# Tail of a four-layer graph network: which engine takes the statistics, biases and last roots of tiles 46 and 47

## Chip, cores and metric

One Trainium2 chip, eight cores, one program on all of them; each core works on an eighth of the graphs (16 graphs of 64 nodes, 384 features) and nothing is exchanged. The metric is the device time of the slowest core in microseconds.

## What is computed

Four graph layers one after the other, each with a residual and a layer norm, all in fp32:

```python
x = _layernorm(x + _L0_gnn_ref(x, adj, ...))   # two DiGCN layers
x = _layernorm(x + _L1_gnn_ref(x, adj, adj, ...))   # attention, 12 heads
x = _layernorm(x + _L2_gnn_ref(x, adj, ...))   # attention with a mask
x = _layernorm(x + _L3_gnn_ref(x, adj, ...))   # two relational layers
```

The tail of the kernel is the second layer of the last of them (temper is the root of 384):

```python
u = u_left * adj_tri + u_left * diag_mask + u_right * swapaxes(adj_tri, 1, 2)
delta_exp_u = exp(u) * adj
attention = delta_exp_u / (sum(delta_exp_u, axis=2) + 1e-10)
h_lin = h @ W_lin.T + b_lin
ctx = attention @ h_lin
h = relu((ctx - mean(ctx)) / (std(ctx, ddof=1) + 1e-3) * ln_a + ln_b)
# and around all of it: x = layernorm(x + h), with 1e-5 added to the variance
```

## The kernel before

**Tiles and stages.** Two graphs make one tile of 128 rows (tokens) and 384 columns, so a core has 8 tiles. Each of the six layers (two DiGCN, two attention, two relational) passes over the 8 tiles; the passes are numbered through, so tile numbers run from 0 to 47 and LAST is 47. The last pass is 40 to 47, and its outputs 44 to 47 are what the tail makes. The stages are software pipelines: over_steps (L364) walks through steps, and in each step every engine does its fixed part for the tiles that stand at different stages. The last two steps are written out by hand, in a function end(s) for each engine. All order is that of the program on each engine; every dependence between engines is a semaphore, wrapped in Count (L179), whose upto(n) is the value that tile n reaches. An engine's instructions run in order, so a wait holds everything behind it.

**Products.** TensorE makes fp32 products of W_lin and the tile from three fp32r products (L529): high by high, high by low, low by high. The context (L592 to L618) is one fp32 product (two matmul records each) of the transposed attention delta_t and the tile's lin_values (h_lin). It waits for the transposed attention, which ScalarE copies out of PSUM in two halves (take_delta_t, L1085), and for the linear values with their bias. For tile 46 ScalarE copies them from PSUM (keep_lin, L995) and GpSimd adds the bias (add_bias, L1792); for tile 47 VectorE does both in one addition (keep_lin of VectorE, L1519) and counts last_lin_kept. Tile 47 has PSUM banks of its own for context and linear values.

**Normalisation of the context.** VectorE takes mean and variance (ctx_statistics, L1214, a bn_stats; ctx_aggregate, L1218, a bn_aggr), GpSimd turns them into a factor (ctx_scale, L1671): the variance to the power 0.5, times the root of 384/383, plus denom (the guard of the sum times 1e-3), to the power -1. VectorE centres and multiplies by ln_a (centre, L1224), and multiplies by the factor and adds ln_b (scale_and_offset, L1243). Attention is not divided by its sum: the factor carries that. For tile 47 GpSimd makes the root only, and VectorE the sum and the reciprocal (scale_of_last, L1231).

**Output.** residual (L1255) takes the relu and adds the layer's input, z_statistics and z_aggregate (L1263, L1267) give mean and variance of that, GpSimd makes scale and shift (z_scale, L1656: add 1e-5, power -0.5, product with minus the mean), ScalarE writes the output (finish, L921). For tile 47 VectorE writes it itself (finish_last, L1273), from mean and scale, beside ScalarE's work on 46. SyncE stores the outputs in the order 44, 45, 46, 47 (L510 to L513), each once its semaphore is there, and last waits for all stores.

**The last step.** VectorE's order is L1541 to L1566: masks and guards of 46 and 47, the rest of output 45, the bias of 47, statistics of contexts 46 and 47, centring of both, then scale, residual and statistics of both interleaved. GpSimd's (L1817 to L1822): bias of 46, scale of output 45, scales of contexts 46 and 47, scales of outputs 46 and 47. ScalarE's (L1109 to L1116): exponentials of both, linear values of 46, attention copy of 46, output 44, attention copy of 47, outputs 45 and 46. TensorE's: scores and linear products of both, the two transpositions (transpose_delta, L583), contexts 46 and 47.

## Time and profile before

| | |
|---|---|
| median of 3 runs | 373.43 us (373.29 to 373.51) |
| the profiled execution's own time | 373.06 us |
| its span (slowest core, core 0) | 371.3 us |
| spans of the other cores | 369.7 to 371.2 us |
| busy: TensorE, VectorE, ScalarE, GpSimd | 354.3, 269.0, 210.3, 206.8 us |

The span runs from the first to the last instruction on a core; the execution's own time has the start and the end around it too. Busy time is a sum over the span and says nothing of the order. Rows of a timeline give the start, the duration, the engine, the line in the kernel (L...), the operation, output and inputs with their shapes, and in brackets how long the engine sat idle before and what ended that. Two neighbouring rows may overlap by up to 0.1 us, since an engine begins an instruction before the last one has left it.

### The profile page before, as it was taken

Reading aid. Unit: us, or ns where it says so; the run is one execution under the profiler, and the core shown is the slowest. Engines: PE = TensorE matmul, PEld = TensorE weight load, DVE = VectorE, ACT = ScalarE, POOL = GpSimd, SP = SyncE. Lnnn points to the kernel's source line nnn. Section 1 sums busy time; section 2 is a strip of 40 time slices with the busy share of each in tenths; the row PEclk is TensorE's granted clock in tenths of the full one; section 3 lists DMA queues with packets and bytes.
Section 4 is the critical chain, followed back from the end, with each engine's and each line's share of the span. In section 5 each row is a group of like instructions: output and inputs, shape, how many; then the busy total and the mean of one; then the engine's idle time right before and its main releaser. Section 6 shows DMA issues by size and latency. Waiting matters only on the chain.

```text
span 371.3 us, 9348 instructions; the slowest of 8 cores (369.7 to 371.3 us)
## 1 busy us (share of the span) xinstructions
PE 354.3 (95%) x3206; PEld 318.7 (86%) x3206; DVE 269.0 (72%) x742; ACT 210.3 (57%) x462; POOL 206.8 (56%) x394
## 2 busy tenths in 40 slices
PE   6899999999999999999999999999999999999970
PEld 3887798898988999999999999999899898998950
DVE  2549789998997977888876795665465664566785
ACT  4655767666665374655566757655655536345340
POOL 7045636447677362444455666677573553656763
PEclk9899999999999999999999999999999999999995
DMA  7890423301202113113121311433221000010111
GB/s 179 199 291 9 116 69 91 113 7 49 68 9 68 28 31 102 29 48 90 27 77 27 91 29 37 107 93 94 70 66 24 10 9 14 9 36 31 34 51 60
DMA packets 21120, 24.05 MB, mean 65 GB/s; under 512 B 11344, under 2 KB 18000, under 8 KB 21072
## 3 DMA queue, kind: packets, MB, share of 16 engines
q1 hardware_dynamic: 21072, 23.44, 24.1%
q8 instruction: 26, 0.43, 0.5%
q14 instruction: 22, 0.18, 0.2%
HBM read 18.62 MB, written 1.57 MB: 54 GB/s over the span
## 4 chain that ended last, share of the span: by engine, by line
PE 86%; DVE 4%; POOL 3%; issue 3%; DMA 2%; ACT 1%; SPq 0%; POOLq 0%; DVEq 0%; ACTq 0%
PE bank L529 61%; PE bank L563 4%; PE bank L760 4%; PE bank L743 4%; PE bank L612 3%; PE bank L715 3%; PE bank L831 3%; PE bank L616 3%; DMA w_raw<-in_weights 2%; PE bank L628 1%; PE bank L589 1%; PE bank L776 1%; DVE stats L1216 1%; POOL attn_work L1707 1%; DMA edges<-in_adj 0%
## 5 line engine op out<-in xcount | busy, mean ns | idle before, releaser
L529 PE MATMUL bank<-w_hi,xt_hi 128*128 128x384 f32 x240 | 87.2, 363 | 1.8 <-DVE w_lo L1168 1.7
L529 PE MATMUL bank<-xt_hi,w_hi 128*128 128x256 f32 x288 | 83.1, 289 | 0.1
L529 PE MATMUL bank<-w_hi,xt_lo 128*128 128x384 f32 x240 | 81.1, 338 | 0.0
L529 PE MATMUL bank<-w_lo,xt_hi 128*128 128x384 f32 x240 | 81.1, 338 | 0.0
L529 PE MATMUL bank<-xt_lo,w_hi 128*128 128x256 f32 x288 | 79.9, 277 | 0.0
L529 PE MATMUL bank<-xt_hi,w_lo 128*128 128x256 f32 x288 | 79.8, 277 | 0.0
L529 PEld LDWEIGHTS bank<-xt_hi,w_hi 128*128 128x128 f32 x288 | 54.1, 188 | 3.1 <-issue 2.7
L1707 POOL TENSOR_TENSOR attn_work<-attn_work,vec 128x384 f32<-128x384 f32 x32 | 33.0, 1053 | 42.7 <-ACT attn_work L953 42.7
L529 PEld LDWEIGHTS bank<-xt_lo,w_hi 128*128 128x128 f32 x288 | 54.2, 188 | 0.0
L529 PEld LDWEIGHTS bank<-xt_hi,w_lo 128*128 128x128 f32 x288 | 54.1, 188 | 0.0
L529 PEld LDWEIGHTS bank<-w_hi,xt_hi 128*128 128x128 f32 x240 | 45.7, 190 | 5.0 <-issue 1.7
L1153 DVE TENSOR_TENSOR xt_lo<-bank,xt_hi 128x384 fp32r<-128x384 f32 x48 | 26.5, 552 | 31.1 <-ACT whole_inputs L890 19.7
L529 PEld LDWEIGHTS bank<-w_lo,xt_hi 128*128 128x128 f32 x240 | 45.8, 191 | 0.0
L529 PEld LDWEIGHTS bank<-w_hi,xt_lo 128*128 128x128 f32 x240 | 45.5, 189 | 0.0
L953 ACT ACTIVATE attn_work<-bank 64x384 f32<-64x384 f32 x64 | 31.0, 485 | 11.3 <-PE bank L529 8.9
L1760 POOL TENSOR_TENSOR attn_work<-attn_work,top 128x384 f32<-128x384 f32 x32 | 26.6, 831 | 19.4 <-DVE top L1440 17.3
L885 ACT ACTIVATE xt_hi<-bank 128x384 fp32r<-128x384 f32 x48 | 23.5, 492 | 22.1 <-PE bank L563 20.2
L1794 POOL TENSOR_TENSOR graph_work<-graph_work,vec 128x384 f32<-128x384 f32 x15 | 15.3, 1023 | 30.8 <-ACT graph_work L999 30.6
L1662 POOL TENSOR_SCALAR zln<-zmv 128x1 f32<-128x1 f32 x32 | 7.6, 238 | 42.9 <-DVE zmv L1271 41.8
L1017 ACT ACTIVATE attn_work<-attn_work 128x384 f32<-128x384 f32 x32 | 16.8, 526 | 22.4 <-POOL attn_work L1760 22.4
L925 ACT ACTIVATE normed<-z,zln 128x384 f32<-128x384 f32 x31 | 22.0, 711 | 10.8 <-POOL zln L1668 10.6
L1161 DVE TENSOR_TENSOR w_lo<-w_raw,w_hi 128x384 fp32r<-128x384 f32 x48 | 26.6, 576 | 0.0
(140 smaller groups left out, 765.2 us busy)
## 6 DMA issues: line engine op xcount, KB each, us to landing
w_raw<-in_weights SPq DMA_DIRECT2D x18, 576.0 KB, 4.4
v_in<-v_kept_tile SPq DMA_DIRECT2D x64, 49.5 KB, 2.0
vec<-in_vectors SPq DMA_DIRECT2D x6, 288.0 KB, 4.6
normed<-in_x SPq DMA_DIRECT2D x8, 192.0 KB, 6.1
edges<-in_adj SPq DMA_DIRECT2D x48, 32.0 KB, 1.8
out<-normed SPq DMA_DIRECT2D x8, 192.0 KB, 1.9
vec<-in_vectors SPq DMA_DIRECT2D x2, 480.0 KB, 6.8
vec<-in_vectors SPq DMA_DIRECT2D x4, 192.0 KB, 5.0
```

The costliest lines, as they stand in the source:

```text
L529: last = nc.tensor.matmul(outp, l(c), r(c), start=(c == 0 and k == 0), stop=(c == C - 1 and k == 2))
L563: last = nc.tensor.transpose(turned(n)[:, c * P:(c + 1) * P], source(n)[:, c * P:(c + 1) * P], ident[:, :])
L743: last = nc.tensor.matmul(bank[halves[g], a, c * P:(c + 1) * P], q_in[rows, buf, c, j, halves[g]], k_in[rows, buf, c, 2 * j + g].rearrange ...
L885: nc.scalar.activation(xt_hi[:, n % 4].rearrange("p c i -> p (c i)"), turned(n), ACT.Copy).then_inc(xt_hi_ready.sem, 1)
L925: nc.scalar.activation(target(n), z_of(n), ACT.Identity, bias=zln[:, n % 2, 2:3], scale=zln[:, n % 2, 1:2]).then_inc(fin_ready.sem, 1)
L953: last = nc.scalar.activation(values[to, n % 2, g * D:(g + 1) * D], bank[halves[g], side_bank(n, m), 0:D], ACT.Copy)
L1017: nc.scalar.activation(probs[:, 2 * first:2 * end], shifted[:, 2 * first:2 * end], ACT.Exp, scale=SCALE[n // PAIRS]).then_inc(probs_ready[ ...
L1153: nc.vector.tensor_tensor(xt_lo[:, n % 4].rearrange("p c i -> p (c i)"), turned(n), xt_hi[:, n % 4].rearrange("p c i -> p (c i)").bitcast( ...
L1161: nc.vector.tensor_tensor(w_lo[:, w, c], w_raw[:, m % RAW, c], w_hi[:, w, c].bitcast(fp32), ALU.subtract).then_inc(weights_lo, 1)
L1707: nc.gpsimd.tensor_tensor(both, both, vec[:, n // PAIRS % 2, g], ALU.add).then_inc(sides_kept[g].sem, 1)
L1760: nc.gpsimd.tensor_tensor(shifted[:, slots], scores[:, slots], top[:, n % 2, slots].unsqueeze(2).broadcast_to([P, count, N]), ALU.subtract ...
L1794: nc.gpsimd.tensor_tensor(lin_values[:, n % 2], lin_values[:, n % 2], vec[:, n // PAIRS % 2, 0], ALU.add).then_inc(lin_kept.sem, 1)
```

## The change

In the last step:

- **Biases.** The linear values of 46, like those of 47, are added to their bias by VectorE straight out of PSUM; ScalarE's copy and GpSimd's addition go. VectorE does 46 ahead of the scale of 45, and 47 behind the residual of 45; the statistics of output 45 follow behind both. The contexts on TensorE wait for last_lin_kept of 1 and 2.
- **Statistics of context 47.** ScalarE makes them: a copy to SBUF with a row sum, minus the mean, squares of the centred row with a row sum, the root. Ahead of that it calls a root of a constant once (load_roots), between the attention copies of 46 and 47. VectorE centres 47 from the copy in SBUF.
- **Roots.** The root for context 46 is ScalarE's, from VectorE's variance; sum and reciprocal for 46 and 47 are VectorE's. GpSimd's ctx_scale is called for neither.
- **Output 46.** Its statistics and root are ScalarE's (four operations), the reciprocal VectorE's, the shift one product on GpSimd; ScalarE writes it as before.
- **Output 47.** Statistics on VectorE as before, the root on ScalarE, the reciprocal on VectorE, which writes it as before.
- **Order.** ScalarE finishes output 44 behind both attention copies and 45 behind the root for context 47. SyncE's order of stores is unchanged.
- A column of 1e-5 is set by GpSimd in its preparation; a few columns and semaphores are new.

```diff
@@ -155,6 +155,11 @@
         hinv = sb("hinv", [P, 2, HEADS])
         hinv2 = sb("hinv2", [P, 2, HEADS])
         heads = sb("heads", [P, D])
+        late = sb("late", [P, 12])
+        eps = sb("eps", [P, 1])
+        CTX_SUM, CTX_NEG, CTX_SQUARES, CTX_ROOT, BEFORE_ROOT = (late[:, k:k + 1] for k in range(5))
+        Z_SUM, Z_NEG, Z_SQUARES, Z_ROOT, Z_FACTOR, Z_SHIFT, LAST_ROOT = (late[:, k:k + 1] for k in range(5, 12))
+        last_factor = sb("last_factor", [P, 1])
         ht_hi, ht_lo = inputs[:, 0:2], inputs[:, 2:4]
...
@@ -612,7 +639,7 @@
                         last = nc.tensor.matmul(bank[halves[g], ctx_bank(n), 0:D], delta2[:, b, halves[g]],
                                                 values[:, b, g * D:(g + 1) * D], start=True, stop=True)
                 else:
-                    pe.wait_ge(*((last_lin_kept, 1) if n == LAST else lin_kept.upto(n)))
+                    pe.wait_ge(*((last_lin_kept, n - LAST + 2) if n >= LAST - 1 else lin_kept.upto(n)))
                     last = nc.tensor.matmul(bank[:, rel_ctx_bank(n), 0:D], delta_t[:, b], lin_values[:, b],
                                             start=True, stop=True)
                 last.then_inc(ctx_ready.sem, 1)
@@ -1099,6 +1126,60 @@
                                          flat_bank[:, TWO_AT[m]:TWO_AT[m] + 2 * D], ACT.Copy
                                          ).then_inc(m_out[m].sem, 2)
+                scratch_of_roots = scores[:, 0:HEADS // 2].rearrange("p h j -> p (h j)")
+
+                def load_roots():
+
+                    act.wait_ge(k_rows_ready, 1)
+                    nc.scalar.activation(LAST_ROOT, eps[:, :], ACT.Sqrt).then_inc(roots_loaded, 1)
+
+                def last_context_statistics():
+
+                    act.wait_ge(*ctx_ready.upto(LAST))
+                    act.wait_ge(*z_summed.upto(2 * RUN - 1))
+                    nc.scalar.activation(heads[:, :], context_bank(LAST), ACT.Identity, accum_out=CTX_SUM
+                                         ).then_inc(last_ctx_sum, 1)
+                    act.wait_ge(last_ctx_sum, 1)
+                    nc.scalar.activation(CTX_NEG, CTX_SUM, ACT.Copy, scale=-1.0 / D).then_inc(last_ctx_mean, 1)
+                    act.wait_ge(*ctx_mean.upto(LAST - 1))
+                    nc.scalar.activation(BEFORE_ROOT, mv[:, (LAST - 1) % 2, 1:2], ACT.Sqrt, scale=float(D) / (D - 1)
+                                         ).then_inc(before_last_root, 1)
+                    act.wait_ge(last_ctx_mean, 1)
+                    nc.scalar.activation(scratch_of_roots, heads[:, :],
+                                         ACT.Square, bias=CTX_NEG,
+                                         accum_out=CTX_SQUARES).then_inc(last_ctx_squares, 1)
+                    act.wait_ge(last_ctx_squares, 1)
+                    nc.scalar.activation(CTX_ROOT, CTX_SQUARES, ACT.Sqrt, scale=1.0 / (D - 1)
+                                         ).then_inc(last_ctx_root, 1)
+
+                def late_z_statistics():
+
+                    n = LAST - 1
+                    act.wait_ge(*z_ready.upto(n))
+                    nc.scalar.activation(scratch_of_roots, z_of(n), ACT.Identity, accum_out=Z_SUM
+                                         ).then_inc(late_z_sum, 1)
+                    act.wait_ge(late_z_sum, 1)
+                    nc.scalar.activation(Z_NEG, Z_SUM, ACT.Copy, scale=-1.0 / D).then_inc(late_z_mean, 1)
+                    act.wait_ge(late_z_mean, 1)
+                    nc.scalar.activation(scratch_of_roots, z_of(n), ACT.Square, bias=Z_NEG, accum_out=Z_SQUARES
+                                         ).then_inc(late_z_squares, 1)
+                    act.wait_ge(late_z_squares, 1)
+                    nc.scalar.activation(Z_ROOT, Z_SQUARES, ACT.Sqrt, bias=eps[:, :], scale=1.0 / D
+                                         ).then_inc(late_z_root, 1)
+
+                def root_of_last_z():
+                    act.wait_ge(roots_loaded, 1)
+                    act.wait_ge(last_z_mean, 1)
+                    nc.scalar.activation(LAST_ROOT, zmv[:, LAST % 2, 1:2], ACT.Sqrt, bias=eps[:, :]
+                                         ).then_inc(last_z_root, 1)
+
+                def finish_late():
+                    n = LAST - 1
+                    act.wait_ge(late_z_shift, 1)
+                    act.wait_ge(late_z_factor, 1)
+                    nc.scalar.activation(target(n), z_of(n), ACT.Identity, bias=Z_SHIFT, scale=Z_FACTOR
+                                         ).then_inc(fin_ready.sem, 1)
+
                 def end(s):
                     if s == RUN + 1:
@@ -1108,12 +1189,15 @@
                     elif s == RUN + 2:
                         exponentials(LAST - 1)
                         exponentials(LAST)
-                        keep_lin(LAST - 1)
                         take_delta_t(LAST - 1)
+                        load_roots()
+                        take_delta_t(LAST)
                         finish(LAST - 3)
-                        take_delta_t(LAST)
+                        last_context_statistics()
                         finish(LAST - 2)
-                        finish(LAST - 1)
+                        late_z_statistics()
+                        root_of_last_z()
+                        finish_late()
                 def body(s, item):
                     if s > RUN:
...
@@ -1223,6 +1307,12 @@
             def centre(n):
+                if n == LAST:
+                    dve.wait_ge(last_ctx_mean, 1)
+                    nc.vector.scalar_tensor_tensor(out=y_of(n), in0=heads[:, :], scalar=CTX_NEG,
+                                                   in1=layer_vector(n, last_rows(n)[0]), op0=ALU.add,
+                                                   op1=ALU.mult).then_inc(centred.sem, 1)
+                    return
                 dve.wait_ge(*ctx_mean.upto(n))
                 nc.vector.scalar_tensor_tensor(out=y_of(n), in0=context(n), scalar=mv[:, n % 2, 0:1],
                                                in1=layer_vector(n, last_rows(n)[0]), op0=ALU.subtract,
@@ -1232,13 +1322,22 @@
                 b = LAST % 2
-                dve.wait_ge(*ln_root.upto(LAST))
+                dve.wait_ge(last_ctx_root, 1)
                 dve.wait_ge(*denom_ready.upto(LAST))
-                nc.vector.tensor_scalar(ln[:, b, 2:3], ln[:, b, 1:2], (float(D) / (D - 1)) ** 0.5, denom[:, b],
-                                        ALU.mult, ALU.add).then_inc(ln_sum.sem, 1)
-                dve.wait_ge(*ln_sum.upto(LAST))
+                nc.vector.tensor_tensor(ln[:, b, 2:3], CTX_ROOT, denom[:, b], ALU.add).then_inc(last_sum, 1)
+                dve.wait_ge(last_sum, 1)
                 nc.vector.reciprocal(ln[:, b, 6:7], ln[:, b, 2:3]).then_inc(last_scale, 1)
                 dve.wait_ge(last_scale, 1)
+
+            def scale_before_last():
+                n = LAST - 1
+                dve.wait_ge(before_last_root, 1)
+                dve.wait_ge(*denom_ready.upto(n))
+                nc.vector.tensor_tensor(ln[:, n % 2, 2:3], BEFORE_ROOT, denom[:, n % 2], ALU.add
+                                        ).then_inc(before_last_sum, 1)
+                dve.wait_ge(before_last_sum, 1)
+                nc.vector.reciprocal(ln[:, n % 2, 6:7], ln[:, n % 2, 2:3]).then_inc(before_last_scale, 1)
+                dve.wait_ge(before_last_scale, 1)
             def scale_and_offset(n):
                 dve.wait_ge(*centred.upto(n))
@@ -1246,6 +1345,8 @@
                     dve.wait_ge(*fin_ready.upto(n - 2))
                 if n == LAST:
                     scale_of_last()
+                elif n == LAST - 1:
+                    scale_before_last()
                 else:
                     dve.wait_ge(*ln_scale.upto(n))
                 nc.vector.scalar_tensor_tensor(out=y_of(n, done=True), in0=y_of(n), scalar=ln[:, n % 2, 6:7],
@@ -1270,10 +1371,25 @@
                     dve.wait_ge(*zln_shift.upto(n - 2))
                 nc.vector.bn_aggr(zmv[:, n % 2], zstats[:, n % 2]).then_inc(z_mean.sem, 1)
-            def finish_last(n):
-                dve.wait_ge(*zln_scale.upto(n))
-                dve.wait_ge(*z_mean.upto(n))
-                nc.vector.tensor_scalar(target(n), z_of(n), zmv[:, n % 2, 0:1], zln[:, n % 2, 1:2],
+            def last_z_statistics():
+                dve.wait_ge(*z_ready.upto(LAST))
+                nc.vector.bn_stats(zstats[:, LAST % 2], z_of(LAST)).then_inc(last_z_stats, 1)
+
+            def factor_of_late():
+                dve.wait_ge(late_z_root, 1)
+                nc.vector.reciprocal(Z_FACTOR, Z_ROOT).then_inc(late_z_factor, 1)
+
+            def last_z_aggregate():
+                dve.wait_ge(last_z_stats, 1)
+                dve.wait_ge(*zln_shift.upto(LAST - 2))
+                nc.vector.bn_aggr(zmv[:, LAST % 2], zstats[:, LAST % 2]).then_inc(last_z_mean, 1)
+
+            def finish_last():
+                dve.wait_ge(last_z_root, 1)
+                nc.vector.reciprocal(last_factor[:, :], LAST_ROOT).then_inc(last_z_factor, 1)
+                dve.wait_ge(last_z_factor, 1)
+                dve.wait_ge(last_z_mean, 1)
+                nc.vector.tensor_scalar(target(LAST), z_of(LAST), zmv[:, LAST % 2, 0:1], last_factor[:, :],
                                         ALU.subtract, ALU.mult).then_inc(last_ready, 1)
             def digcn_steps():
@@ -1544,26 +1660,24 @@
                         guard(LAST - 1)
                         mask(LAST)
                         guard(LAST)
+                        keep_lin(LAST - 1)
                         scale_and_offset(LAST - 2)
                         residual(LAST - 2)
+                        keep_lin(LAST)
                         z_statistics(LAST - 2)
                         z_aggregate(LAST - 2)
-                        keep_lin(LAST)
                         ctx_statistics(LAST - 1)
                         ctx_aggregate(LAST - 1)
-                        ctx_statistics(LAST)
-                        ctx_aggregate(LAST)
                         centre(LAST - 1)
                         centre(LAST)
                         scale_and_offset(LAST - 1)
                         residual(LAST - 1)
                         scale_and_offset(LAST)
-                        z_statistics(LAST - 1)
                         residual(LAST)
-                        z_aggregate(LAST - 1)
-                        z_statistics(LAST)
-                        z_aggregate(LAST)
-                        finish_last(LAST)
+                        last_z_statistics()
+                        factor_of_late()
+                        last_z_aggregate()
+                        finish_last()
                 def body(s, item):
                     layer_begins(2, s - 3)
...
@@ -1689,8 +1804,6 @@
                     pool.wait_ge(*ctx_mean.upto(n))
                     nc.gpsimd.tensor_tensor(at[1], var, plus_half[:, :], ALU.pow).then_inc(ln_root.sem, 1)
-                    if n == LAST:
-                        return
                     pool.wait_ge(*ln_root.upto(n))
                     pool.wait_ge(*denom_ready.upto(n))
                     nc.gpsimd.tensor_scalar(at[2], at[1], (float(D) / (D - 1)) ** 0.5, denom[:, b],
@@ -1814,12 +1927,10 @@
                         ctx_scale(LAST - 2)
                         z_scale(LAST - 3)
                     elif s == RUN + 2:
-                        add_bias(LAST - 1)
                         z_scale(LAST - 2)
-                        ctx_scale(LAST - 1)
-                        ctx_scale(LAST)
-                        z_scale(LAST - 1)
-                        z_scale(LAST)
+                        pool.wait_ge(late_z_factor, 1)
+                        pool.wait_ge(late_z_mean, 1)
+                        nc.gpsimd.tensor_tensor(Z_SHIFT, Z_NEG, Z_FACTOR, ALU.mult).then_inc(late_z_shift, 1)
                 def body(s, item):
                     layer_begins(2, s - 3)
```

## Rows read from the trace of the kernel before

**Rows 1.** Cores: span and mean granted TensorE clock.

```profile
core 0: 371.3 us, clock 0.984
```

**Rows 2.** Timeline, TensorE, tail: start us, us, line, operation, tiles, [idle before <-releaser].

```profile
356.99 0.27 PE L589 MATMUL bank<-ident,graph_work 128*128 128x128 f32 x1
...
358.49 0.34 PE L529 MATMUL bank<-w_hi,xt_lo 128*128 128x384 f32 x1
358.67 0.27 PE L589 MATMUL bank<-ident,graph_work 128*128 128x128 f32 x1
359.13 1.53 PE L616 MATMUL bank<-graph_work 128*128 128x384 f32 x4 [0.19 <-POOL graph_work L1794]
```

**Rows 3.** Chain of waits in order of time, tail: start us, us, what.

```profile
361.99 0.56 POOL ln L1699
...
367.54 0.57 POOL zln L1665
```

**Rows 4.** Timeline, VectorE, tail.

```profile
356.81 0.15 DVE L1199 TENSOR_SCALAR denom<-dsum 128x1 f32<-128x1 f32 x1
...
360.05 0.57 DVE L1216 BATCH_NORM_STATS2 stats<-bank 128x6 f32<-128x384 f32 x1 [0.62 <-PE bank L616]
...
361.41 1.11 DVE L1227 SCALAR_TENSOR_TENSOR y<-bank,mv,vec 128x384 f32<-128x384 f32 x2
362.64 0.62 DVE L1251 SCALAR_TENSOR_TENSOR y_b<-y,ln,vec 128x384 f32<-128x384 f32 x1
363.29 0.56 DVE L1260 SCALAR_TENSOR_TENSOR z<-y_b,normed 128x384 f32<-128x384 f32 x1
363.77 0.21 DVE L1237 TENSOR_SCALAR ln<-ln,denom 128x1 f32<-128x1 f32 x1
...
364.21 0.62 DVE L1251 SCALAR_TENSOR_TENSOR y_b<-y,ln,vec 128x384 f32<-128x384 f32 x1
364.74 0.55 DVE L1265 BATCH_NORM_STATS2 zstats<-z 128x6 f32<-128x384 f32 x1
...
366.38 0.18 DVE L1271 BATCH_NORM_AGGREGATE zmv<-zstats 128x2 f32<-128x6 f32 x1
368.14 0.48 DVE L1276 TENSOR_SCALAR normed<-whole_inputs,zmv,zln 128x384 f32<-128x384 f32 x1 [1.58 <-POOL zln L1665]
```

**Rows 5.** Timeline, GpSimd, tail.

```profile
366.89 0.27 POOL L1668 TENSOR_SCALAR zln<-zmv,zln 128x1 f32<-128x1 f32 x1
367.24 0.21 POOL L1662 TENSOR_SCALAR zln<-zmv 128x1 f32<-128x1 f32 x1
```

**Rows 6.** Timeline, SyncE's queue: three loads in a row, the last two stores.

```profile
16.68 1.38 SPq L419 DMA_DIRECT2D normed<-in_x  x3
...
367.92 1.06 SPq L513 DMA_DIRECT2D out<-normed  x2
```

**Rows 7.** Groups by form, ScalarE, whole run: busy us, mean ns, idle before.

```profile
L1017 ACT ACTIVATE attn_work<-attn_work 128x384 f32<-128x384 f32 x32 | 16.8, 526 | 22.4 <-POOL attn_work L1760 22.4
```

**Rows 8.** Timeline, ScalarE, tail.

```profile
357.19 0.49 ACT L999 ACTIVATE graph_work<-bank 128x384 f32<-128x384 f32 x1 [0.92 <-PE bank L529]
...
358.98 0.45 ACT L1090 ACTIVATE graph_work<-bank 64x64 f32<-64x64 f32 x2 [0.23 <-PE bank L589]
...
367.19 0.71 ACT L925 ACTIVATE normed<-z,zln 128x384 f32<-128x384 f32 x1 [6.14 <-POOL zln L1668]
```

**Rows 9.** Timeline, ScalarE, the first 10 us.

```profile
0.79 1.28 ACT L885 ACT_TABLE_LOAD   x1 [0.79 <-PEq L1892]
4.83 0.49 ACT L885 ACTIVATE xt_hi<-bank 128x384 fp32r<-128x384 f32 x1 [2.76 <-PE bank L563]
...
8.62 0.33 ACT L939 ACTIVATE graph_work<-graph_work,low 128x64 f32<-128x64 f32 x1
8.86 0.19 ACT L939 ACTIVATION_READ_ACCUMULATOR graph_work<-graph_work,low 128x1 f32 x1
```

**Rows 10.** Stretches, us, busy us by engine, clock, DMA share, GB/s: one store.

```profile
330.00:331.00 1.00, 1.00 (x11) 1.00 (x10) 0.72 (x3) 0.21 (x1) 0.81 (x3) 1.00 0.53 197
```

24 lines of the change are left out of this document (23 added, 1 removed).

## The prediction

> **What bounds the kernel now.** I read the cores first, then the chain of waits, then the tail engine by engine. Core 0 is the slowest, 371.3 us [rows 1]; ahead of the tail TensorE is busy nearly throughout. The change leaves that stream alone; it acts on what follows it. The last matmuls, the contexts of tiles 46 and 47, run from 359.13 to 360.66 [rows 2], so 10.6 us of the span have no TensorE work in them at all. In the chain of waits the reader is to see that this tail is one chain that alternates between VectorE and GpSimd [rows 3]: VectorE takes statistics, GpSimd raises one value per partition to a power (0.56 to 0.57 us each time), VectorE goes on. Between 360.05 and 366.56 VectorE is nearly always busy or just about to be [rows 4]. After that it sits idle for 1.58 us until GpSimd has finished the factor of output 47, because GpSimd first does output 46's scale and shift (to 367.16) and only then 47's, to 368.11 [rows 3, 4, 5]. The last product is written at 368.62, its store is issued at 368.64 (the two issues end at 367.92 + 1.06, the last takes 0.34) [rows 6], and the span ends 2.66 us later. So the end is set by VectorE's queue, by GpSimd's queue behind it, and by the last store.
>
> The sum is made against the profiled execution: 373.06 us, which is the span of 371.3 and 1.76 around it. The median of the runs is 373.43, that is 0.37 more; a difference found in the trace is taken off the median.
>
> **Prices on ScalarE.** A 128x384 function without a pointer operand takes 0.526 us (SBUF) [rows 7]; the finish with two pointer operands (scale and bias) takes 0.71 [rows 8], so a pointer costs (0.711 - 0.526)/2 = 0.09. A 128x64 one with one pointer takes 0.33 [rows 9], so 320 columns cost 0.711 - 0.09 - 0.33 = 0.29 and one column about 0.05 less than 64: a 128x1 operation is 0.2 us without a pointer and 0.29 with one. A sum over the row (accum_out) is a further instruction of 0.19 that starts 0.24 after a 0.33 one, so the sum is there 0.10 later than the product [rows 9]. Hence sum of context 47: 0.49 (a PSUM copy of that size is 0.49 [rows 8]) + 0.10; squares with a pointer 0.62 + 0.10; sum of output 46 0.53 + 0.10. What the trace does not show is ScalarE waiting for its own result. VectorE does so within 0.03 us (362.64 + 0.62 = 363.26, the residual that needs it at 363.29) [rows 4], GpSimd within 0.08 (366.89 + 0.27 = 367.16, next 367.24) [rows 5]. ScalarE answers TensorE within 0.04 (358.67 + 0.27 = 358.94, the copy at 358.98) [rows 2, 8]. I take 0.03, the nearest row, and keep 0.10 as the other end.
>
> **Part 1: biases on VectorE, context matmuls.** Before, ScalarE copied product 46 at 357.19 [rows 8] and GpSimd added the bias until 358.98; TensorE waited for it until 359.13 [rows 2]. Now VectorE adds it straight from PSUM: it is free at 356.96 [rows 4], starts with the product at 357.18 and ends at 357.74 (0.56, as for the residual, also two inputs of 384 [rows 4]). Scale and offset of 45 (0.62) and its residual (0.56) follow, 357.65 to 358.86, and the bias of 47 can start at 358.87, hardly later than its product allows (last matmul 358.49 + 0.34 = 358.83) [rows 2]. So that addition costs nothing here; it takes the place of idle time later. The statistics of output 45 (0.56 + 0.18) now follow at 359.33 and end at 360.10. Before, VectorE idled 0.62 us up to 360.05 [rows 4]; now it reaches the statistics of context 46 at 360.04. No gain and no loss up to there. ScalarE takes the transposed attention of 46 at 357.29 (transposed 356.99 + 0.27, and 0.45 for the copy) instead of after its copy of the product, until 357.74 [rows 2, 8], and context 46 starts right behind the transposition of 47, at about 358.75, and is done at 359.6. That is 0.4 us early and nothing uses it.
>
> **Part 2: the table of the square root.** The kernel loaded one table in its whole run, 1.28 us [rows 9]; the square root is not among its functions so far. The load and the first root stand between the two attention copies: 357.74 + 1.28 + 0.2 = 359.25, while the transposition of 47 is ready at 358.94 [rows 2]. So the copy of 47 begins 0.2 us later than its 358.98 of before and ends at about 359.67, and context 47 takes 359.72 to 360.55 (between 0.77, half of the four matmuls' 1.53, and 0.89, the time from the first of them until its result is used at 360.05; I take 0.83 [rows 2, 4]). That still is before its old end, 360.66, as it no longer queues behind 46. Below, the load could cost as little as nothing (if it is placed in idle time); above, the trace excludes only what exceeds 1.28 + 2.76 = 4.04 us, since ScalarE sat idle that long behind the load before its first use of it [rows 9]. I take the load's own 1.28.
>
> The Trainium skill, page "ScalarE: Activation LUTs", section "What ACT_TABLE_LOAD costs", has the same 1283 ns for the load but adds a drain of about 1380 ns, 2.66 us in all for a switch. The trace agrees with the first figure and shows nothing of the second; by the page the sum would be the case of rival B with 1.38 us more, 373.6 us as an estimate.
>
> **Part 3: statistics of context 47 on ScalarE.** ScalarE finishes 44 first (0.71, to 360.3), starts at 360.60, has the sum at 361.19, minus the mean at 361.42, the root for 46 at 361.52, the squares at 362.16, the root for 47 at 362.39. VectorE loses the statistics of 47 (0.68 in start times, half of the 1.36 from 360.05 to 361.41 for two tiles [rows 4]). It does those of 46 at 360.04, the aggregate at 360.64, the centring of 46 at 360.85, that of 47 at 361.46 (mean of 47 plus 0.03; it would be free at 361.38: 0.08 lost). Then, instead of waiting for GpSimd until 362.55 [rows 3], a 0.2 addition and a 0.16 reciprocal on VectorE (the pair takes 0.44 from 363.77 to 364.21 [rows 4]): 361.97 to 362.34, and scale and offset of 46 at 362.37, against 362.64 [rows 4]. Gain so far 0.27. GpSimd's three steps for 46 and the power of 47 go.
>
> **Part 4: output 46 on ScalarE.** From 362.37 on, VectorE keeps its old steps: residual of 46 + 0.65, sum of 47 + 0.48, scale and offset of 47 + 0.44 [rows 4], so 363.02, 363.50, 363.94; then residual of 47 at 364.59. The statistics of 46 (0.55 [rows 4]) and their aggregate are gone from it. Statistics of 47 run 365.17 to 365.73. ScalarE meanwhile finishes 45 (now behind the root of 47: 362.30 to 363.0, its store 2 us later than before, which nobody waits for) and takes 46: ready 363.58, sum 364.24, mean 364.47, squares 365.22, root 365.54. VectorE's reciprocal for it at 365.65 finds it with 0.1 to spare; the aggregate of 47, queued behind, ends at 365.98, against 366.56.
>
> **Part 5: last root and last stores.** Root on ScalarE 366.01 to 366.30, reciprocal to 366.49, product 366.52 to 367.00 (0.48 [rows 4]); it ended at 368.62. That step alone turns 1.58 us of waiting into 0.54. GpSimd's one product (0.27 [rows 5], 0.1 to start) gives the shift of 46 at 366.18, and ScalarE writes 46 from 366.21 to 366.92 (0.71 [rows 8]), against 367.90. Now both outputs are ready together, and SyncE stores 46 first: issues back to back are (1.38 - 0.43)/2 = 0.47 apart [rows 6]. So 46 is issued at 366.94 and 47 at 367.41, not at 367.02. The issue itself is 0.43 instead of 0.34 in such a series. The transfers: one store fills the DMA engines for 0.53 us [rows 10], so two at 0.47 collide for 0.06.
>
> **Sum.** 368.64 - 367.41 = 1.23, less 0.09, less 0.06: 1.1 us earlier. 373.06 - 1.1 = 371.96 for a profiled run, 373.43 - 1.1 = 372.3 for the median. The memset of the added constant and its wait (0.1 to 0.15) lie in GpSimd's preparation, ahead of a long idle time, and cost nothing.
>
> **Rivals.**
> A: ScalarE's dependent steps are dearer. With 0.10 per wait for its own result, the row sums counted in full (0.19) and 0.25 for a small operation, the mean of 47 comes at 361.66 (0.2 us lost instead of 0.08), and output 46's root 0.5 later, where VectorE waits for it with the aggregate of 47 queued behind. Gain 1.1 - 0.1 - 0.45 = about 0.5: 372.9 us. For it: no row shows such a chain on ScalarE. Against: its waits for other engines cost 0.03.
> B: the table switch costs more than its row. It sits ahead of the attention copy of 47, so every extra us moves context 47, its mean, and with them VectorE, whose centring of 47 stands ahead of all of 46. Up to 1.1 + 0.1 = 1.2 extra it eats the gain; beyond, the kernel is slower. At the bound of 4.04 it is 2.76 extra, so 1.6 us slower: 375.0. The case near its middle (1.4 extra) is 373.6. Against: the row of the load has its end at 1.28.
> C: the copies, squares and identities between the roots need the old table, so the engine switches to and fro, eight loads of 1.28, five of them on the path: 6.4 - 1.1 = 5.3 slower, 378.7. The one load in rows 9 serves the exponential and all of these functions, which says nothing of the root's table. The Trainium skill, "ScalarE: Activation LUTs", section "Table sets: the hidden batching unit", has the cheap functions in every set, which would exclude this.
> D: the change does only the last step well, as VectorE waits elsewhere (an instruction fetch, say): the 0.6 us from parts 3 and 4 stay away, and 1.04 - 0.4 for the store queue = 0.6 is left, 372.8.
>
> **How the numbers follow.** My forecast has a chance of 0.66 (372.3, own range 371.9 to 372.7), A 0.11, D 0.06, B 0.14 (0.10 near 373.6, 0.04 well beyond), C 0.03. A measurement can tell 0.2%, 0.75 us, so faster is under 372.68 and slower above 374.18. Faster: 0.66 and 0.02 of A and D. Same: the rest of A and D, and B's near case, 0.25. Slower: 0.07. The range 371.8 to 373.4 leaves out B, C and a little below.
>
> **What would show it.** Right: one further table load of 1.28 us and the root within 0.05 behind it; context 47 done by 360.6; scale and offset of 46 about 0.3 earlier; VectorE's last product starting 0.55 behind the last aggregate; the two last stores about 0.47 apart. Wrong: an idle stretch behind the table load (B), more table loads (C), VectorE waiting for ScalarE before the centring of 47 or the reciprocal of 46 (A), or stores further apart because 46 is late.

## The result, and the profile after

The changed kernel takes 371.77 us (median of 13 runs) and the kernel before, timed beside it, 373.29 us. The ratio is 0.9969, with a 95% interval of 0.9954 to 0.9984, so 1.2 us faster (0.6 to 1.7). I had forecast 1.1 us and 372.3; the 373.43 us from which I had taken 1.1 becomes 372.3 by this ratio, while the two medians of this series lie 1.5 us apart. Ratios here and below are formed from the fast runs alone, without those in which the cores of a die show a lower clock and the time is longer.

The profiled execution of the changed kernel took 373.3 us, more than the median. The cores say why (span of each core, mean granted TensorE clock):

```profile
core 0: 368.5 us, clock 0.992
core 1: 370.0 us, clock 0.993
core 2: 371.3 us, clock 0.985
...
core 6: 369.6 us, clock 0.993
```

Core 2 reaches the tail late. Its transposition of tile 47 starts at 359.23, while the other cores start it between 356.51 and 358.09. Before, that start lay between 357.03 and 358.67. The change does not touch what comes ahead of it, and it moves by 2 us from core to core. Spans are therefore a poor measure of this change. Everything below is counted from **T, the start of TensorE's last transposition** on the core in question. Counted so, the tail of one program agrees from core to core within 0.03 us up to the last product wherever GpSimd holds nobody up.

| from T, us | before, 8 cores | after, 8 cores |
|---|---|---|
| context 46 starts | 0.45 to 1.37 | 0.11 |
| context 47 ends | 1.98 to 2.90 | 2.03 |
| output 46 written | 9.21 to 10.14 | 8.36 to 8.37 |
| last product (output 47) ends | 9.93 to 10.86 | 8.47 to 8.49 |
| issue of the last store ends | 10.30 to 11.21 | 9.19 to 9.21 |
| span ends | 12.46 to 13.46 | 11.87 to 12.07 |

TensorE on core 2 of the changed kernel (start us, us, line, operation, tiles, idle before):

```profile
359.23 0.27 PE L616 MATMUL bank<-ident,graph_work 128*128 128x128 f32 x1
359.34 0.81 PE L643 MATMUL bank<-graph_work 128*128 128x384 f32 x2
360.35 0.91 PE L643 MATMUL bank<-graph_work 128*128 128x384 f32 x2 [0.20 <-ACT graph_work L1117]
```

Context 46 starts 0.11 after T; it stood at 0.46 in [rows 2]. Context 47 is now a row of its own. It waits for ScalarE's attention copy, which ends at T + 1.07.

ScalarE on the same core, from the attention copy of 46 to the writing of output 46:

```profile
357.86 0.45 ACT L1117 ACTIVATE graph_work<-bank 64x64 f32<-64x64 f32 x2 [1.02 <-PE bank L616]
358.33 1.28 ACT L1134 ACT_TABLE_LOAD   x1
359.62 0.20 ACT L1134 ACTIVATE late<-eps 128x1 f32<-128x1 f32 x1
359.85 0.45 ACT L1117 ACTIVATE graph_work<-bank 64x64 f32<-64x64 f32 x2
...
361.30 0.49 ACT L1140 ACTIVATE heads<-bank 128x384 f32<-128x384 f32 x1 [0.27 <-PE bank L643]
361.69 0.19 ACT L1140 ACTIVATION_READ_ACCUMULATOR heads<-bank 128x1 f32 x1
361.91 0.20 ACT L1143 ACTIVATE late<-late 128x1 f32<-128x1 f32 x1
362.02 0.19 ACT L1145 ACTIVATE late<-mv 128x1 f32<-128x1 f32 x1
...
362.89 0.20 ACT L1152 ACTIVATE late<-late 128x1 f32<-128x1 f32 x1
...
365.94 0.29 ACT L1167 ACTIVATE late<-late,eps 128x1 f32<-128x1 f32 x1
366.70 0.29 ACT L1173 ACTIVATE late<-zmv,eps 128x1 f32<-128x1 f32 x1 [0.47 <-DVE zmv L1385]
366.90 0.69 ACT L1180 ACTIVATE normed<-z,late 128x384 f32<-128x384 f32 x1
```

The second table load of the program takes 1.28 us, the same as the first [rows 9]; it begins 0.02 us behind the attention copy, and the root follows 0.01 us behind it. The sum of context 47 is a copy of 0.49 and an accumulator read of 0.19, and minus the mean starts 0.03 behind that read. The small operations take 0.20, with a pointer operand 0.29. All of these are the prices of the prediction.

VectorE, and then SyncE's queue, on the same core:

```profile
357.75 0.56 DVE L1639 TENSOR_TENSOR graph_work<-bank,vec 128x384 f32<-128x384 f32 x1 [0.23 <-PE bank L556]
...
360.59 0.53 DVE L1300 BATCH_NORM_STATS2 stats<-bank 128x6 f32<-128x384 f32 x1
...
362.15 0.62 DVE L1312 SCALAR_TENSOR_TENSOR y<-heads,late,vec 128x384 f32<-128x384 f32 x1 [0.15 <-ACT late L1143]
...
363.07 0.62 DVE L1352 SCALAR_TENSOR_TENSOR y_b<-y,ln,vec 128x384 f32<-128x384 f32 x1
...
364.58 0.62 DVE L1352 SCALAR_TENSOR_TENSOR y_b<-y,ln,vec 128x384 f32<-128x384 f32 x1
...
366.31 0.15 DVE L1380 RECIPROCAL late<-late 128x1 f32<-128x1 f32 x1
366.42 0.18 DVE L1385 BATCH_NORM_AGGREGATE zmv<-zstats 128x2 f32<-128x6 f32 x1
367.03 0.16 DVE L1389 RECIPROCAL last_factor<-late 128x1 f32<-128x1 f32 x1 [0.42 <-ACT late L1173]
367.23 0.48 DVE L1392 TENSOR_SCALAR normed<-whole_inputs,zmv,last_factor 128x384 f32<-128x384 f32 x1
```

```profile
367.62 0.81 SPq L540 DMA_DIRECT2D out<-normed  x2
```

The reader is to see five things. The bias of 46 comes straight from PSUM at 357.75. The centring of 47 waits 0.15 us for the mean. Scale and offset of 46 start at T + 3.84; on core 0 before, that was 362.64 - 358.67 = 3.97 [rows 2, 4]. The last reciprocal waits 0.42 for the root, where the last product used to wait 1.58 for GpSimd [rows 4]. The two stores are issued in one go, 0.81 us for both.

### The profile page after: what moved, and what is told of

It is laid out like the page before. It is cut to its first block, busy times and chain, and to the rows that moved or that the text cites. A ratio compares the mean times of both kernels' runs of the same rounds, so it can differ in the third digit from the quotient of the medians.

```text
span 371.3 us, 9351 instructions; the slowest of 8 cores (368.5 to 371.3 us)
## 1 busy us (share of the span) xinstructions
PE 354.6 (96%) x3206; PEld 319.1 (86%) x3206; DVE 268.8 (72%) x743; ACT 215.1 (58%) x477; POOL 201.8 (54%) x385
## 4 chain that ended last, share of the span: by engine, by line
PE 89%; DVE 3%; issue 2%; ACT 2%; DMA 2%; POOL 1%; SPq 0%; DVEq 0%; POOLq 0%; ACTq 0%
PE bank L556 63%; PE bank L590 4%; PE bank L787 4%; PE bank L770 4%; PE bank L858 3%; PE bank L639 3%; PE bank L742 3%; PE bank L643 3%; DMA w_raw<-in_weights 2%; PE bank L655 1%; PE bank L616 1%; PE bank L803 1%; POOL attn_work L1820 1%; DVE y_b L1352 0%; DVE bank L1291 0%
## 5 line engine op out<-in xcount | busy, mean ns | idle before, releaser
L1907 POOL TENSOR_TENSOR graph_work<-graph_work,vec 128x384 f32<-128x384 f32 x14 | 14.0, 1002 | 30.7 <-ACT graph_work L1026 30.7
L1125 ACT ACTIVATE m_kept<-bank 128x768 f32<-128x768 f32 x16 | 13.0, 813 | 21.3 <-PE bank L556 20.7
```

Source lines behind the costliest of these rows:

```text
L1907: nc.gpsimd.tensor_tensor(lin_values[:, n % 2], lin_values[:, n % 2], vec[:, n // PAIRS % 2, 0], ALU.add).then_inc(lin_kept.sem, 1)
```

## Experiments

Each changed one thing, except e12, which joins two. "Before" and "after" are the two kernels above. A ratio is that of the time to the kernel before, timed in the same series, with its 95% interval. The diffs are abridged: they show which steps moved, came or went.

### Bias alone (e1)

```diff
  # kernel before; GpSimd, ScalarE, VectorE, last step
- add_bias(LAST - 1)
- keep_lin(LAST - 1)            # ScalarE's copy
+ keep_lin(LAST - 1)            # VectorE, behind guard(LAST)
  scale_and_offset(LAST - 2)
  residual(LAST - 2)
+ keep_lin(LAST)
  z_statistics(LAST - 2)
  z_aggregate(LAST - 2)
- keep_lin(LAST)
```

> The kernel before with part 1 alone: biases of 46 and 47 on VectorE, statistics of output 45 behind both; all the rest as before. T is the start of the last transposition (tile 47). Theory: GpSimd's addition of the bias was late on some cores (the contexts of 46 and 47 began 0.46 us after T on core 0 but 0.97 on core 3 and 1.37 on core 7), and moving it makes all cores alike: contexts 46 at T + 0.1 everywhere. But the scale of output 45 now stands ahead of the scale of context 46 on GpSimd and comes 0.7 us later, so the cores end their last product at about T + 10.4 each (before: 9.93 to 10.86 by core); the time is 373.3, within 0.3. Rival, that part 1 is worth nothing and costs nothing: 9.93 to 10.86 by core as before.

Contexts start at T + 0.11 on all cores, the last product ends at T + 10.36 or 10.37 on seven cores (one at 10.65), and the time is 373.13 us against 373.18 (ratio 0.9985, 0.9967 to 1.0003). TensorE on core 7 of the kernel before shows what went:

```profile
357.54 0.27 PE L589 MATMUL bank<-ident,graph_work 128*128 128x128 f32 x1
358.91 1.53 PE L616 MATMUL bank<-graph_work 128*128 128x384 f32 x4 [1.09 <-POOL graph_work L1794]
```

There it waits 1.09 us for GpSimd's bias, where core 0 waited 0.19 [rows 2]. GpSimd on core 3 of e1 shows the price:

```profile
358.19 0.21 POOL L1662 TENSOR_SCALAR zln<-zmv 128x1 f32<-128x1 f32 x1 [2.80 <-DVE zmv L1270]
...
359.38 0.55 POOL L1691 TENSOR_TENSOR ln<-mv,plus_half 128x1 f32<-128x1 f32 x1
```

The scale of output 45 starts only at T + 1.53 and holds up the scale of context 46 until T + 2.72 (on core 0 before: T + 2.3). So part 1 alone evens the cores at a level 0.4 us above the best cores and 0.5 below the worst. I read from this that it pays only once GpSimd no longer makes the scale of the contexts; that is argued from the waits, not measured by itself.

### Without the store of output 46 (e2)

The store of output 46 is left out; its computation stays.

```diff
+ if n != LAST - 1:
      sp.dma_start(out_t[n % PAIRS], normed[:, n % PAIRS]).then_inc(stored, 16)
```

> The changed kernel without the store of output 46 (that output is left out, its computation stays). Theory: the two last stores, issued 0.4 us apart, share the DMA engines, and this costs 0.5 us beside the 0.3 us by which the second issue waits. The last product then still ends at T + 8.5, and from its end to the end of the span it is 2.7 us instead of 3.5; 0.8 us faster than the changed kernel. Rival, that the longer end (3.5) comes from something else than the store of 46: 3.2 to 3.5 stays.

Miss. The last product ends at T + 8.48, the one issue at T + 8.88, and the span at T + 11.72 to 11.88. From the product to the end it is 3.24 to 3.40 us, against 3.40 to 3.59 after: 0.1 to 0.2 less instead of 0.8. The median is 371.64 us. So the store of 46 is not what stretches the end; counted from the end of the last issue it is even longer here, 2.8 to 3.0 us against 2.7 to 2.9. Transfer by tenths of a microsecond on core 0 of e2 (columns: stretch, busy us by engine, TensorE's clock, DMA share of 16 engines, GB/s):

```profile
367.60:367.70 0.10, 0.00 (x0) 0.00 (x0) 0.00 (x0) 0.00 (x0) 0.00 (x0) 0.50 0.23 62
367.70:367.80 0.10, 0.00 (x0) 0.00 (x0) 0.00 (x0) 0.00 (x0) 0.00 (x0) 0.50 0.21 82
367.80:367.90 0.10, 0.00 (x0) 0.00 (x0) 0.00 (x0) 0.00 (x0) 0.00 (x0) 0.50 0.00 0
...
368.00:368.10 0.10, 0.00 (x0) 0.00 (x0) 0.00 (x0) 0.00 (x0) 0.00 (x0) 0.50 0.04 15
```

The store's packets are through at 367.7. Then come 8 KB that belong to an instruction queue (82 GB/s for 0.1 us; the DMA queues of that stretch list one such packet), and at 368.0 one last packet of 1.5 KB, a row of the store. On all cores this packet of the instruction queue begins at T + 10.0 to 10.2, and the last row is through at T + 10.4 to 10.6. From there to the end of the span another 1.3 us pass, against 0.7 to 1.0 in e11 below; why that is longer is open.

### The store of 46 issued by ScalarE (e3)

```diff
  # ScalarE, behind finish_late
+ act.wait_ge(*fin_ready.upto(n))
+ nc.scalar.dma_start(out_t[n % PAIRS], normed[:, n % PAIRS]).then_inc(stored, 16)
```

> The changed kernel with the store of output 46 issued by ScalarE, so that the store of 47 need not wait behind it on SyncE. Theory (the transfers share 16 DMA engines, 0.5 us of full use each, and the first cannot start before 46 is ready): no gain or under 0.15 us, the end of the span 3.3 to 3.5 us after the last product. Rival (the issue in series is what costs): 0.3 us faster.

A miss as well. SyncE's last issue ends at T + 8.84 instead of 9.20, yet the span ends at T + 12.25 to 12.35, 0.3 us later than after (372.52 us, ratio 0.9979, 0.9964 to 0.9994). From the last product it is 3.8 us, where 3.3 to 3.5 were expected, and from the end of SyncE's issue 3.4 to 3.5, against 2.7 to 2.9 after. An earlier issue is worth nothing here. An instruction packet begins at T + 10.4 to 10.5 in this kernel, and the last row is through at T + 11.1 to 11.3, as in after. Why the span then takes longer still to end is open.

### Without the early root (e4)

```diff
- load_roots()
- act.wait_ge(roots_loaded, 1)
```

> The changed kernel without the early root of a constant, so that the table is loaded right ahead of the first root that is needed, that for context 46, behind the mean of 47. Theory (a switch is the load's 1.28 us and nothing more, hidden in the changed kernel but for 0.2 us): that root is there 1.28 us later than before minus the 0.2, VectorE waits for it ahead of the scale of 46, 0.8 us slower than the changed kernel (last product at T + 9.3). Rival (a drain of 1.4 us more that the changed kernel happens to hide): 2.2 us slower, T + 10.7.

The last product ends at T + 9.22 instead of 8.48, so 0.74 later, on all cores; 372.75 us, ratio 0.9999 (0.9982 to 1.0016). ScalarE on core 0:

```profile
359.50 0.20 ACT L1143 ACTIVATE late<-late 128x1 f32<-128x1 f32 x1
359.72 1.28 ACT L1145 ACT_TABLE_LOAD   x1
361.02 0.20 ACT L1145 ACTIVATE late<-mv 128x1 f32<-128x1 f32 x1
```

The load stands in the chain, takes 1.28, begins 0.02 behind the operation ahead of it, and the root it was for starts 0.02 behind its end. Rival B, a switch that costs more than its row, falls. The early root is worth 0.74 us at the last product.

### The last root on GpSimd (e5)

```diff
- act: Sqrt(variance of 47);  dve: reciprocal
+ pool: variance + 1e-5;  power -0.5      # behind the shift of 46
```

> The changed kernel with the factor of output 47 made by GpSimd as before (add 1e-5, power -0.5), behind its shift of 46; no root of 47 on ScalarE and no reciprocal on VectorE. T is the start of the last transposition. Theory (price of the step: two GpSimd operations and their waits, some 1.1 to 1.2 us, against root and reciprocal, 0.6): last product at T + 9.0 instead of 8.48; output 46 is written 0.15 earlier, as the root of 47 no longer stands ahead of it; the span ends 0.2 to 0.5 later, 0.5 if it follows the last product. Rival, that GpSimd's queue was the cost and not its power: last product within 0.15 of T + 8.48.

The last product ends at T + 8.96, as expected 0.48 later. But the span, expected 0.2 to 0.5 later, ends at T + 11.24 to 11.49, half a microsecond **earlier** than after, and the time is 371.29 us (ratio 0.9949, 0.9929 to 0.9969). The wait of 1.10 for GpSimd on core 0:

```profile
365.89 0.48 DVE L1389 TENSOR_SCALAR normed<-whole_inputs,zmv,zln 128x384 f32<-128x384 f32 x1 [1.10 <-POOL zln L1935]
```

From the end of the last issue (T + 9.32) to the end of the span it is 1.9 to 2.2 us here, and 2.7 to 2.9 after. The step costs 0.48 and something behind the stores gives 0.7 back. VectorE's program is one instruction shorter in this kernel (1083 in the trace, waits included, instead of 1084), because the reciprocal has gone and the waits changed.

### 46 first (e8)

```diff
  centre(LAST - 1)
- centre(LAST)
  scale_and_offset(LAST - 1)
  residual(LAST - 1)
+ centre(LAST)
  scale_and_offset(LAST)
  residual(LAST)
- last_z_statistics()
  factor_of_late()
+ last_z_statistics()
  # ScalarE: finish_late() ahead of root_of_last_z()
```

> The changed kernel with VectorE finishing the scale and residual of 46 ahead of the centring of 47, its reciprocal for 46 ahead of the statistics of 47, and ScalarE writing output 46 ahead of the root of 47. Theory: 46 is ready 0.5 us earlier and output 46 written at T + 7.6 instead of 8.36; VectorE idles 0.3 instead of 0.15 for the root of context 46, so the last product ends at T + 8.6. The store of 47 is then issued at once (T + 8.63 instead of 8.77) and no longer meets that of 46: 0.1 us faster than the changed kernel if an instruction fetch is what stretches the last store, 0.5 to 0.6 faster if it is the store of 46. Rival: ScalarE writing 46 delays the root of 47 by up to 0.7, slower.

Output 46 is written at T + 7.93 (0.43 earlier, 7.6 expected), the last product ends at T + 8.82 (8.6 expected), the last issue at T + 9.18 as in after, the span at T + 11.40 to 11.55; 371.32 us, ratio 0.9948 (0.9934 to 0.9962). Core 0 shows both costs, VectorE's wait for the root of context 46 and ScalarE's root of 47 behind output 46:

```profile
360.06 0.16 DVE L1336 TENSOR_TENSOR ln<-late,denom 128x1 f32<-128x1 f32 x1 [0.31 <-ACT late L1145]
```

```profile
364.21 0.71 ACT L1180 ACTIVATE normed<-z,late 128x384 f32<-128x384 f32 x1 [0.60 <-POOL late L1933]
364.82 0.28 ACT L1173 ACTIVATE late<-zmv,eps 128x1 f32<-128x1 f32 x1
```

The last issue ends when it did, and the rest is 2.2 to 2.4 us instead of 2.7 to 2.9. By the expectation, a span that ends 0.5 earlier would speak for the store of 46 as the cause. The trace shows another: here the instruction packet begins at T + 10.4 to 10.5, as the last row of the stores is through, so no row is left to wait behind it.

### Code moved on ScalarE (e9) and on VectorE (e10)

```diff
+ for _ in range(96):           # 96 waits, which become 48 instructions
+     act.wait_ge(x_loaded[0], 16)        # e9; dve in e10
  take_hi(0)                              # e9; take_lo(0) in e10
```

> The changed kernel with 48 more wait instructions (already satisfied) on ScalarE at the start, where it sits idle: its code moves by 3 KB, no work changes. Theory: the last store lands 2.5 us or more after its issue, not 1.9, because one 8 KB packet of an instruction queue shares a DMA engine with it, and that packet is fetched when ScalarE's program nears its end (the added instructions put a piece of it beyond a boundary); moved, the fetch meets the store at another time, and from the last issue's end to the end of the span it is 2.1 to 2.3 us instead of 2.75: 0.5 faster at the end (some of it lost if the start grows). Rival (another engine's code, or no fetch at all): 2.75 stays.

> The same shift of 48 satisfied waits (3 KB), on VectorE instead of ScalarE. Theory that the fetch is ScalarE's: 2.75 us from the last issue's end to the end of the span, as in the changed kernel. Rival, that it is VectorE's: 2.1 to 2.3 us. If both kernels show 2.75, the fetch is of neither, or not the cause.

The added waits cost the start far more than I thought (T is at 360.5 to 362.9, and the times are 377.44 and 375.97 us), so only the tail can be read. In both the last product ends at T + 8.48 and the last issue at T + 9.20. The span ends at T + 11.93 to 12.02 with ScalarE's code moved, as in after, and at T + 11.14 to 11.54 with VectorE's. In e9 the packet begins at T + 9.9 to 10.0, as in after; in e10 none is recorded in the last 5 us of the span. I had named the wrong engine: the packet goes with VectorE's code.

### One wait less on VectorE (e11), and with 46 first (e12)

```diff
  # finish_last, VectorE
  dve.wait_ge(last_z_factor, 1)
- dve.wait_ge(last_z_mean, 1)   # the root waited for it already
```

> The changed kernel with one redundant wait of VectorE left out (for the mean of output 47, which the root already waited for): VectorE's code is one instruction, 64 bytes, shorter, as it was with the last root on GpSimd. No work changes: last product at T + 8.48, last issue ended at T + 9.20. Theory A (whether VectorE's last fetch happens at all before the end hangs on the length of its code): from the last issue's end to the end of the span 2.05 us instead of 2.75, 0.6 us faster. Theory B (the fetch comes at a time given by VectorE's progress, and with the last root on GpSimd it was only the later or wider timing that avoided it): 2.75 stays.

> The kernel with 46 first, with the same redundant wait of VectorE left out. Last product at T + 8.82, last issue ended at T + 9.18. Theory A: 2.05 us from there to the end of the span instead of 2.3, some 0.2 us faster than with 46 first alone. Theory B: 2.3 stays.

In e11 every time up to the last issue is that of after (8.47 to 8.49, 9.19 to 9.21), and the span ends at T + 11.16 to 11.51 instead of 11.87 to 12.07: 0.65 us earlier in the mean of the cores, for one instruction (9350 in the profile instead of 9351). Here is the end of the stores on core 0 of after, then of e11 (columns as above):

```profile
366.70:366.80 0.10, 0.00 (x0) 0.00 (x0) 0.00 (x0) 0.00 (x0) 0.00 (x0) 0.50 0.83 307
366.80:366.90 0.10, 0.00 (x0) 0.00 (x0) 0.00 (x0) 0.00 (x0) 0.00 (x0) 0.50 0.41 123
366.90:367.00 0.10, 0.00 (x0) 0.00 (x0) 0.00 (x0) 0.00 (x0) 0.00 (x0) 0.50 0.01 0
367.00:367.10 0.10, 0.00 (x0) 0.00 (x0) 0.00 (x0) 0.00 (x0) 0.00 (x0) 0.50 0.13 15
367.10:367.20 0.10, 0.00 (x0) 0.00 (x0) 0.00 (x0) 0.00 (x0) 0.00 (x0) 0.50 0.10 15
...
367.40:367.50 0.10, 0.00 (x0) 0.00 (x0) 0.00 (x0) 0.00 (x0) 0.00 (x0) 0.50 0.08 31
367.50:367.60 0.10, 0.00 (x0) 0.00 (x0) 0.00 (x0) 0.00 (x0) 0.00 (x0) 0.50 0.05 15
```

```profile
368.00:368.10 0.10, 0.00 (x0) 0.00 (x0) 0.00 (x0) 0.00 (x0) 0.00 (x0) 0.50 0.49 169
368.10:368.20 0.10, 0.00 (x0) 0.00 (x0) 0.00 (x0) 0.00 (x0) 0.00 (x0) 0.50 0.07 16
368.20:368.30 0.10, 0.00 (x0) 0.00 (x0) 0.00 (x0) 0.00 (x0) 0.00 (x0) 0.50 0.00 0
```

The instruction queue in the DMA view, core 0: after, 366 to 367 us, then e11, 370 to 371 us (packets, MB, share of 16 engines):

```profile
q14 instruction: 1, 0.01, 2.2%
```

```profile
q14 instruction: 1, 0.01, 3.2%
```

In after the packet of the instruction queue begins at 366.5, amid both stores; some six rows of a store then trickle in until 367.6, at a DMA share that one or two of the 16 engines can make up. That these engines are behind because of the packet is inferred from its place in time. In e11 nothing follows 368.2, and the packet comes at 370, past the end of the span (369.0). On the eight cores the last row is through at T + 11.1 to 11.2 in after and at T + 10.4 to 10.5 in e11. In the kernel before, one packet lay at 368.2, 0.6 us ahead of the first of the stores, and a second began at 370.3, as the last row was through; neither held up a row.

The other runs agree. Wherever the trace has 1084 instructions on VectorE (before, after, e2, e3, e4, e8, e9), such a packet begins 1.4 to 2.1 us behind VectorE's last product; with 1083 (e5, e11, e12) it begins 3.4 to 4.1 us behind it, when the span has ended. In e4 the product is 0.74 us later than in after, and so is the packet.

e12 ends at T + 11.07 to 11.28, the earliest of all. The medians do not resolve these steps: e11 has 372.0 us (ratio 0.9967, 0.9950 to 0.9985), e12 371.51 (0.9977, 0.9959 to 0.9995), after 0.9969, and e8 0.9948 in another series. Start-up and the long middle part vary by more than 0.5 us from core to core, as T shows. From the last issue it is 1.9 to 2.1 us in e12 (2.05 expected). So e12 has the shortest tail in the trace, while the best ratios measured are e8's and e5's; that any of them beats after by its time is not shown, since the intervals overlap.

### 46 back on VectorE (e6)

```diff
  # after; VectorE, GpSimd, ScalarE
- late_z_statistics(); factor_of_late(); finish_late()
+ z_statistics(LAST - 1); z_aggregate(LAST - 1)
+ z_scale(LAST - 1)
+ finish(LAST - 1)
```

> The changed kernel without part 4: statistics of output 46 on VectorE, its scale and shift by GpSimd's three operations, as before. T is the start of the last transposition. Theory (VectorE's queue sets the end, some 0.6 us of it goes back): last product at T + 9.0 to 9.1 instead of 8.48, output 46 written at T + 9.0 to 9.1 instead of 8.36, last issue ended at T + 9.8 to 9.9; slower than the changed kernel by about 0.6 us. Rival, that part 4 only moves work off an engine that waits anyway: T + 8.5 to 8.6.

The last product ends at T + 9.06 to 9.08 (0.59 later), output 46 is written at T + 9.04 to 9.06, and the last issue ends at T + 9.87 to 10.04; 372.61 us, ratio 0.9988 (0.9969 to 1.0007). The span ends at T + 11.85 to 12.20. In the mean that is the same as after (11.97 and 11.95), and the 0.6 us expected did not come, as from the last issue to the end it is 1.9 to 2.3 us here: VectorE has 1086 instructions, and the packet begins at T + 9.2, ahead of the first row of the last stores (T + 9.9).

### The last root alone (e7)

```diff
  # kernel before
- z_scale(LAST)                                 # GpSimd
+ Sqrt(constant)                                # ScalarE, early root, behind finish(LAST - 2)
+ Sqrt(variance + 1e-5)                         # ScalarE, ahead of finish(LAST - 1)
+ reciprocal                                    # VectorE, ahead of finish_last
```

> The kernel before with part 5 alone: the root of output 47 on ScalarE (with the early root of a constant behind output 45, in ScalarE's idle time), the reciprocal on VectorE; GpSimd keeps 46. Theory: the last product ends 1.0 us earlier by core (core like the old core 0: T + 9.0 instead of 9.95), but output 46 is still written at T + 9.23, its store is issued first, and the last issue ends at T + 10.05 instead of 10.30: 0.1 to 0.3 us faster than the kernel before. Rival, that the last product alone sets the end: 0.9 us faster.

On the undelayed cores the last product ends at T + 9.0 (0.95 earlier) and output 46 at T + 9.24, as before; the last issue ends at T + 10.07 to 10.20, and the span at T + 12.39 to 12.50, against 12.46 to 12.67 before. 372.68 us against 372.7, ratio 1.0002 (0.9991 to 1.0013). Nearly the whole gain of the step is lost behind the store of 46: the last root pays only when output 46 is early too, as part 4 makes it.

## Why the prediction was right, and where it was not

On core 0 the chain up to the last issue came out within 0.15 us of the forecast; the part behind it, and what the cores other than core 0 gain, did not.

**Part 1, biases and contexts: right in time, wrong in "nothing uses it".** VectorE took the bias of 46 0.23 us behind its guard of 47 as forecast, and context 46 came early. I read core 0 alone, where GpSimd's bias was only 0.19 late. On cores 2, 3, 4 and 7 it was 0.5 to 1.1 late, and their last products 0.3 to 0.9 behind core 0's. Those cores gained up to 2.4 us at the last product, not 1.5. The slowest core sets the time, and which core that is changes, so this belongs in the sum.

**Part 2, the table: right.** 1.28 us for the load, the copy of 47 at T + 0.62 (forecast 0.58), context 47 at T + 1.12 (1.05). The 1380 ns of drain of the Trainium skill ("ScalarE: Activation LUTs", "What ACT_TABLE_LOAD costs") do not show: in after and in e4 the load begins 0.02 us behind the operation ahead of it, and the next one starts 0.01 to 0.02 us behind the load. Rivals B and C are out; there was one further load.

**Parts 3 and 4: right, each within 0.15 us.** Scale of 46 at T + 3.84 where 3.70 was forecast, scale of 47 at 5.35 (5.27), the last aggregate ended at 7.37 (7.31). What was short is the wait from VectorE to ScalarE, 0.10 from the aggregate to the root instead of 0.03, and context 47's 0.91 instead of 0.83. Experiment e6 puts part 4 at 0.59 us.

**Part 5: right up to the last issue, mis-sized behind it.** The last product ended 1.47 earlier on core 0's footing (forecast 1.62) and the last issue ended at 9.20 instead of 10.30, 1.10 earlier. The sum had 1.23 less 0.09, so 1.14. But from there to the end of the span it took 2.68 to 2.87 us instead of 2.14 to 2.37, and I had allowed 0.06 for two stores that overlap. The missed term is about 0.5, and it is no overlap: e2 has no store of 46 and shows it too, e11 and e10 remove it with both stores in place. What the sum left out is the instruction packet that falls amid the last stores.

**Sum.** The tail of core 0 became 0.64 us shorter, not 1.1 (12.63 to 11.99), and the mean over the eight cores 0.9 (12.84 to 11.95). The forecast of 1.1 and the measured 1.2 (0.6 to 1.7) agree by luck: a missed cost of 0.5 behind the stores and a missed gain on the cores where GpSimd was late nearly cancel. That the cores with the late bias make up the difference follows from the table of tails; no run isolates it, since the middle part of the kernel varies by more. Rivals A and D did not happen: ScalarE's own waits are 0.03, as taken.

## What to carry to other kernels

In a tail of single steps, price each engine's chain against one event that all cores share, such as the last matmul, and read every core: the slowest core of one profile may not be the one whose wait you remove. Work taken off a queue pays only if what stood behind it was late; here the last root alone gave nothing, the biases alone nothing that could be measured, both with the rest 1.2 us. When the last store follows close on the last computation, look at its landing time and not at the issue, and at which small DMA packets fall into it.

## What the runs showed that I had not expected

- With one 8 KB instruction packet amid the last stores their last row is through 0.6 to 0.8 us later, and the span ends 0.65 later (after against e11). Whether it falls there hangs on the length of VectorE's program: one instruction less moved it past the end (e11), 48 more also removed it (e10), 48 more on ScalarE did nothing (e9).
- 48 wait instructions, put at the start, moved T by 4.4 us (ScalarE) and 3.9 us (VectorE) in the mean of the cores. Most of that is their own time, although all but the first are satisfied when they come up: in the trace they follow each other every 0.077 us on ScalarE and every 0.098 us on VectorE, so 48 of them take 3.7 and 4.7 us. On core 0 ScalarE's first copy starts at 8.57 in e9 and at 4.71 in after.
- From the end of the last issue to the end of the span it is 1.9 to 2.3 us where the instruction packet stays clear of the stores (e1, e5, e6, e10, e11, e12), 2.1 to 2.4 where it begins as the last row is through (before, e8), 2.7 to 2.9 where it falls among them (after, e4, e9), and 3.4 to 3.5 when the other store comes from ScalarE's queue (e3); the last is not explained.
